# One expert layer's loop redistributed over the engines, and two attention layers written out with two batches alternating

## The diff under test

In the first expert layer, the hidden bias is no longer a second matmul; VectorE adds it into a new buffer `hb`, and clips from there. The output bias becomes a 97th row of w2, met by a row of ones in `hT`, and the scale is multiplied into w2 once before the loop. The eviction of a routed block moves from VectorE to ScalarE as a plain copy; the separate addition of a shared tile is one instruction less. The bias table is loaded on 128 partitions instead of one. In all expert layers the first group's rows are counted inside the loop over batches, before its last batch. The two attention layers are written out for their eight batches; each engine now interleaves the later steps of batch b-1 with the early steps of batch b, and the PSUM banks are laid out anew. The layer norm's count of batches per phase is adjusted for this.

```diff
@@ routed_experts: loads and the matmuls @@
+    K2 = R + 1 if swiglu else R
+    w2 = big[0:K2, N * PJ * F:N * PJ * F + N * FT * D].rearrange("p (e f d) -> p e f d", e=N, f=FT)
-        rows = 1 if swiglu else P
-        b1 = spare.lay([rows, N * PJ * F])
-        b2 = spare.lay([P, N * D])
+        b1 = spare.lay([P, N * PJ * F])
+        k.load(key, b1, k.W[key + "_b1"].partition_broadcast(P), before)
+        if swiglu:
+            k.load(key, big[R:K2, N * PJ * F:N * PJ * F + N * D], k.W[key + "_b2"].partition_broadcast(1))
...
             if swiglu:
-                eng.matmul(ps[:, hid_bank(i), 0:PJ * F], x, w, start=True, stop=False)
-                m = eng.matmul(ps[:, hid_bank(i), 0:PJ * F], k.all_ones[0:1, :],
-                               of(b1.rearrange("p (e f) -> p e f", e=N), e).rearrange("p a f -> p (a f)"), start=False, stop=True)
+                m = eng.matmul(ps[:, hid_bank(i), 0:PJ * F], x, w, start=True, stop=True)
...
                 route_logits(b - 1)
+            if b == GB + 2:
+                count(0)
         route_logits(B - 1)
-        for gr in range(2):
-            count(gr)
+        count(1)
@@ routed_experts: ScalarE @@
+        def evict_block(i):
...
+            eng.wait_ge(y, i + 1)
...
+            eng.copy(yb[:, ld % YSLOTS, c % NB % 4, :], ps[:, 6 + i % 2, 0:D]).then_inc(block_out, 1)
...
-            if 0 <= i + LEAD < n:
+            if not swiglu and 0 <= i + LEAD < n:
                 activate(i + LEAD)
             if 0 <= i < n:
                 copy_hidden(i)
+            if swiglu and 0 <= i - 1 and is_block(i - 1):
+                evict_block(i - 1)
+            if swiglu and 0 <= i + LEAD < n:
+                activate(i + LEAD)
@@ routed_experts: VectorE @@
                 eng.wait_ge(hid, i + 1)
...
+                eng.tensor_tensor(hb[:, i % 2, :], ps[:, hid_bank(i), 0:PJ * F],
+                                  of(b1.rearrange("p (e f) -> p e f", e=N), e).rearrange("p a f -> p (a f)"), ALU.add).then_inc(biased, 1)
+
+        def clip(i, e):
+            eng.wait_ge(biased, i + 1)
...
+                eng.tensor_scalar(dst[:, i % 2, :], hb[:, i % 2, p * F:(p + 1) * F], of(lim[:, 5], e)[:, 0, p:p + 1],
+                                  of(lim[:, 4], e)[:, 0, p:p + 1], ALU.max, ALU.min).then_inc(clipped, 1)
...
-                if swiglu:
-                    m = eng.scalar_tensor_tensor(to, out, of(half_scale, e), of(b2.rearrange("p (e d) -> p e d", e=N), e).rearrange("p a d -> p (a d)"),
-                                                 ALU.mult, ALU.add)
...
-            m = eng.tensor_tensor(up, up, s5[0:1, :, 2:3].to_broadcast([1, N, F]), ALU.add)
+            eng.tensor_tensor(up, up, s5[:, :, 2:3].to_broadcast([P, N, F]), ALU.add)
+            eng.memset(hT[R:K2].rearrange("p a f s -> p (a f s)"), 1.0)
...
+            m = eng.tensor_tensor(w2[0:R, :, 0, :], w2[0:R, :, 0, :], half_scale[0:R].unsqueeze(2).to_broadcast([R, N, D]), ALU.mult)
...
             if swiglu and 0 <= i + 1 < n:
                 glue(i + 1)
-            if 0 <= i - 1 < n:
-                evict(i - 1, experts_of.pop(i - 1))
+            if swiglu and 0 <= i + LEAD < n:
+                clip(i + LEAD, experts_of.pop(i + LEAD))
+            if swiglu and 0 <= i + 1 < n:
+                gate(i + 1)
+            if 0 <= i - 1 < n and not (swiglu and is_block(i - 1)):
+                evict(i - 1, experts_of.pop(i - 1, E))
@@ linear_attention: TensorE's order (the other engines likewise) @@
-        with eng.Fori(0, B // 2) as i:
-            for half in range(2):
-                batch(i * 2 + half, half)
+        for b in range(B + 1):
+            if b < B:
+                project(b, 0)
+            if b:
+                mix(b - 1)
+            if b < B:
+                project(b, 1)
+            if b:
+                project_out(b - 1)
+            if b < B:
+                project(b, 2)
+                turn(b, 0)
+            if b + 1 < B:
+                k.ln_transpose(eng, pos, b + 1, 1 - b % 2)
+            if b:
+                turn_back(b - 1)
+            if b < B:
+                turn(b, 1)
+                outer(b)
@@ window_attention: TensorE's order @@
+    scores = ps[:, 3:5, :].rearrange("p b c -> p (b c)")[:, 0:T3 * 2 * P].rearrange("p (t c) -> p t c", t=T3)
...
-        with eng.Fori(0, B // 2) as i:
-            for half in range(2):
-                batch(i * 2 + half, half)
+        for b in range(B + 1):
+            if b < B:
+                project(b)
+            if b:
+                turn(b - 1)
+            if b < B:
+                score(b)
+            if b + 1 < B:
+                transpose_next(b + 1)
+            if b:
+                mix(b - 1)
+            if b < B:
+                values(b)
```

More of the change, by code:

```diff
@@ L47 @@
 }
+UNROLLED = (L3A, L1A, )
 ROUTED = (L0F, L1F, L2F, L3F,)
@@ L737, in routed_experts @@
     if swiglu:
-        gc, uc, th, sg = (k.carve([P, 2, F]) for _ in range(4))
+        hb, gc, uc, th, sg = k.carve([P, 2, PJ * F]), *(k.carve([P, 2, F]) for _ in range(4))
         lim = k.carve([P, 6, N, 2])
         half_alpha, half_scale = k.carve([P, N]), k.carve([P, N])
-        ty = k.carve([P, 2, D])
     s = lambda name: k.phase_sem(f"{key}_{name}")
@@ L853, in output @@
             eng.wait_ge(hT_ready, i + 1)
-            if i > 1:
+            if swiglu and i > 1:
+                if is_block(i - 2):
+                    eng.wait_ge(block_out, ITEMS[i - 2][1] + 1)
+                else:
+                    eng.wait_ge(y_out, ITEMS[i - 2][1] + 1)
+            elif i > 1:
                 eng.wait_ge(y_out, i - 1)
@@ L918, in copy_hidden @@
                 eng.wait_ge(y, i - 1)
-            to, at_ = hT[:, i % 2].rearrange("p f s -> p (f s)"), ps[0:R, 5, 0:FT * P]
+            to, at_ = hT[0:R, i % 2].rearrange("p f s -> p (f s)"), ps[0:R, 5, 0:FT * P]
             (eng.activation(to, at_, ACT.Relu) if relu else eng.copy(to, at_)).then_inc(hT_ready, 1)
         eng.wait_ge(k.h_done, 8 * (pos + 1))
-        for b in range(B):
+        for b in range(GB + 2):
             xT_copy(b)
@@ L931, in act @@
             eng.activation(lim[:, 3], lim[:, 2], ACT.Ln, bias=1.0).then_inc(limits, 1)
-        for gr in range(2):
-            exponent(gr)
+        exponent(0)
+        for b in range(GB + 2, B):
+            xT_copy(b)
+        exponent(1)
         if swiglu:
@@ L1087, in evict @@
                 r = ROWS[t % T3]
[L1088 to L1094, removed]
+                eng.tensor_tensor(k.h[0:r, t, :], k.h[0:r, t, :], out[0:r], ALU.add).then_inc(y_out, 1)
         def combine(t):
@@ L1117, in dve @@
             eng.tensor_copy(lim[:, 0], s5[:, :, 3:5]).then_inc(limits, 1)
+            eng.tensor_scalar(half_scale, s5[:, :, 1], 0.5, None, ALU.mult).then_inc(scaled, 1)
         normalise(0)
@@ L1158, in dve @@
                 combine(waiting.pop(0))
[L1159 to L1162, removed]
+        if shared:
+            eng.wait_ge(y_out, 2 * GT if swiglu else n)
         for t in waiting:
@@ L1203, in store @@
         def store(ld):
-            eng.wait_ge(y_out, first + last_of(ld) + 1)
+            if swiglu:
+                eng.wait_ge(block_out, last_of(ld) + 1)
+            else:
+                eng.wait_ge(y_out, first + last_of(ld) + 1)
             eng.dma_start(rows_of(k.y_dram, ld), yb[:, ld % YSLOTS, 0:LOADS[ld][2], :]).then_inc(stored[ld % YSLOTS], 16)
@@ L1231, in linear_attention, with project, turn, outer @@
     last, last_relu, back, set_up, rstd = s("p"), s("p_relu"), s("p_turned"), s("set_up"), s("rstd")
+    base, used, h_base = k.ln_base[pos], 8 * k.ln_pos[pos], 8 * (pos + 1)
+    KVQ = (1, 2, 0)
     def pe(eng):
[L1234 to L1246, removed]
+        def project(b, n):
+            if n == 0:
+                eng.wait_ge(k.ln_xT, b + base + 1)
+            if b:
+                eng.wait_ge(relued, 3 * (b - 1) + n + 1)
+            m = eng.matmul(ps[:, n, 0:L], w[:, KVQ[n] * D:(KVQ[n] + 1) * D], k.xT[:, b % 2, 0:L], start=True, stop=True)
+            m.then_inc(projected, 1)
+        def turn(b, n):
+            eng.wait_ge(relued, 3 * b + n + 1)
+            if b:
+                eng.wait_ge(copied, 2 * (b - 1) + n + 1)
+            for t in range(T3):
+                m = eng.transpose(ps[0:ROWS[t], 3 + n, t * D:(t + 1) * D], xs[:, KVQ[n], t * P:t * P + ROWS[t]], k.ident[:])
+                if n == 0 and t == 0:
+                    m.then_inc(k.xT_used, 1)
+            m.then_inc(turned, 1)
+        def outer(b):
             eng.wait_ge(copied, 2 * b + 2)
+            if b:
+                eng.wait_ge(last_relu, b)
             for t in range(T3):
@@ L1269, in relu, with rectify @@
             return eng.activation(dst, src, ACT.Relu, bias=cols[:, 2, j:j + 1], scale=scale[:, j:j + 1])
-        def batch(b, half):
-            for j in range(3):
-                eng.wait_ge(projected, 3 * b + 1 + j)
+        def rectify(b, n):
+            eng.wait_ge(projected, 3 * b + n + 1)
```

(159 more changed lines are left out.)

163 lines of the change are left out of this document (91 added, 72 removed).

## The program it belongs to

```python
def swiglu5(h, alpha, gate_scale, up_shift, gate_clamp_raw, up_clamp_raw):
    g = jnp.clip(h[..., ::2], -gate_clamp, gate_clamp)
    u = jnp.clip(h[..., 1::2], -up_clamp, up_clamp)
    return g * jax.nn.sigmoid(g * alpha) * gate_scale * (u + up_shift)
...
# first expert layer: E = 16 experts, the best K = 2 of each row, hidden width I = 96
z = swiglu5(xf @ shared_w1 + shared_b1, ...) @ shared_w2 + shared_b2
w, idx = jax.lax.top_k(softmax(xf @ gate_w + gate_b), K)      # w then divided by its sum
te = swiglu5(einsum('nd,edh->enh', xf, expert_w1) + expert_b1, ...)
oe = einsum('enh,ehd->end', te, expert_w2) + expert_b2
h = h + einsum('ne,end->nd', cw, oe) + z
...
# second attention layer: each window of 128 sees itself and the window before
sim = einsum('bwid,bwjd->bwij', q, k2) * scale                # causal mask
h = h + (softmax(sim) @ v2) @ w_out.T + b_out
...
# fourth attention layer: no softmax, so k and v are multiplied first
q, k, v = relu(batchnorm(x @ w + b)) for each
h = h + lin_bn_relu(relu(q @ (k.T @ v) * 0.125))
```

## Where the time went without the edit

| | |
|---|---|
| median time of three runs | 2972.97 us |
| time of the profiled execution | 2977.57 us |
| span of the profiled execution | 2975.8 us |
| mean granted TensorE clock | 0.823 |
| TensorE matmuls busy | 2300.8 us (77%) |
| VectorE busy | 1371.9 us (46%) |
| ScalarE busy | 891.3 us (30%) |
| GpSimd busy | 656.3 us (22%) |

### One profiled run, no edit

How to read it: one execution, slowest core, us unless ns; L and a number is a source line. 1 busy time by engine, 2 the same in 40 slices (tenths; PEclk the granted TensorE clock), 3 DMA queues, 4 the chain that set the end, 5 groups by cost and what they waited for, 6 DMA issues and landing times.

```text
span 2975.8 us, 68014 instructions
## 1 busy us (share of the span) xinstructions
PE 2300.8 (77%) x24518; PEld 1712.5 (58%) x24518; DVE 1371.9 (46%) x4144; ACT 891.3 (30%) x2192; POOL 656.3 (22%) x649
## 2 busy tenths in 40 slices
PE   4888888888888865999373891889987599465796
PEld 2777777777777764666253671444443466332685
DVE  4556555565565546556454353332324233323434
ACT  3343343334433321222120330233131144121252
POOL 1211221121112214211313333000000502300534
PEclk6999999899999985555585895999998599765698
DMA  8000000000000003121300222000000112100132
GB/s 239 2 3 3 3 3 3 3 3 4 3 3 3 3 2 110 54 58 54 113 28 17 80 71 75 1 0 0 0 0 0 49 50 58 39 0 0 45 99 71
DMA packets 115706, 100.41 MB, mean 34 GB/s; under 512 B 15113, under 2 KB 106401, under 8 KB 114145
## 3 DMA queue, kind: packets, MB, share of 16 engines
q1 hardware_dynamic: 99010, 71.64, 7.9%
q0 software_dynamic: 16384, 24.47, 3.0%
HBM read 54.74 MB, written 41.20 MB: 32 GB/s over the span
## 4 chain that ended last, share of the span: by engine, by line
PE 53%; issue 20%; DVE 9%; POOL 7%; ACT 3%; DMA 2%; POOLq 1%; DVEq 0%; ACTq 0%; SPq 0%
PE psum L841 8%; PE psum L857 6%; PE psum L1554 5%; PE psum L1534 4%; PE psum L1885 4%; PE psum L849 4%; PE psum L837 3%; PE psum L1788 3%; POOL routed_x L1177 2%; PE psum L836 2%; PE psum L1563 2%; POOL scratch L1187 2%; PE psum L819 1%; POOL scratch L2268 1%; PE psum L798 1%
## 5 line engine op out<-in xcount | busy, mean ns | idle before, releaser
L1788 PE MATMUL psum<-w_l 64*64 64x64 f32 (+1 forms) x13824 | 498.5, 226 | 73.2 <-DVE w_l L2222 29.0
L1788 PEld LDWEIGHTS psum<-w_l 64*64 64x64 f32 x13824 | 461.4, 138 | 121.7 <-issue 104.2
L1187 POOL DMA_INDIRECT scratch<-routed_y,scratch x192 | 197.9, 1031 | 533.6 <-DMA routed_y<-scratch 350.0
L841 PE MATMUL psum<-w_l,scratch 128*128 x620 | 252.1, 521 | 0.8 <-ACT scratch L900 0.8
L857 PE MATMUL psum<-w_l,scratch 128*128 (+3 forms) x1540 | 248.8, 295 | 0.0
L1177 POOL DMA_INDIRECT routed_x<-scratch x192 | 199.8, 1041 | 157.7 <-DVE scratch L1018 100.4
L857 PEld LDWEIGHTS psum<-w_l,scratch 128*128 128x128 f32 (+1 forms) x1540 | 224.8, 213 | 0.6 <-ACT scratch L920 0.4
L1042 DVE TENSOR_TENSOR scratch<-scratch,psum 128x256 f32<-128x256 f32 (+1 forms) x148 | 78.8, 533 | 239.9 <-ACT scratch L907 239.5
L2055 ACT COPY w_l<-psum 128x512 f32<-128x512 f32 (+1 forms) x240 | 130.1, 542 | 182.8 <-PE psum L1788 182.5
L849 PEld LDWEIGHTS psum<-ident,scratch 128*128 128x128 f32 (+1 forms) x770 | 101.7, 143 | 120.0 <-issue 104.7
L1885 PE MATMUL psum<-scratch 128*128 128x128 f32 x768 | 124.2, 338 | 57.7 <-issue 24.3
(11 more groups left out here) (319 smaller groups left out, 4172.8 us busy)
## 6 DMA issues: line engine op xcount, KB each, us to landing
scratch<-routed_x SPq DMA_DIRECT2D x60, 256.0 KB, 3.2
routed_y<-scratch SPq DMA_DIRECT2D x60, 256.0 KB, 2.4
routed_x<-zeros SPq DMA_DIRECT2D x1, 4992.0 KB, 20.4
routed_y<-zeros SPq DMA_DIRECT2D x1, 4992.0 KB, 37.7
w_l<-in_l1f_w SPq DMA_DIRECT2D x2, 2048.0 KB, 14.0
w_l<-in_l2f_w SPq DMA_DIRECT2D x1, 4096.0 KB, 17.8
routed_x<-scratch POOLq DMA_INDIRECT x192, 2.3
scratch<-routed_y,scratch POOLq DMA_INDIRECT x192, 2.6
```

What stands on the lines that cost most here:

```text
L841: m = eng.matmul(ps[:, hid_bank(i, p), 0:F], x, w[:, p * F:(p + 1) * F], start=True, stop=True)
L1187: eng.indirect_dma_start(got[0:r, slot, c, :], None, k.y_dram, bass.IndirectOffsetOnAxis(at[0:r, gr, t % GT, c:c + 1], 0)).then_inc(k.gath ...
L1788: m = eng.matmul(out(p)[h], lhsT(p)[h], rhs(p)[h], start=start, stop=stop)
```

## Expected

The prediction took TensorE to bound the first expert layer's loop and the chain within a batch to hold window attention; 78 - 6 + 4 + 24 + 32 = 132 us saved, from 2973 to 2841 us, range 2795 to 2885.

## On the chip

Faster: a run takes 5.2% less time than it did.

The kernel after takes 2817.08 us, the median of four runs (2815.44 to 2820.78), against 2972.03 us before (also the median of four runs): a ratio of 0.9481, with a 95% interval from 0.9465 to 0.9498. That is 155 us less. The profiled execution took 2816.16 us with a span of 2814.6 us, and its mean granted TensorE clock is 0.854, where it was 0.823.

What follows compares the result with a forecast made beforehand.

Steps and rivals of the forecast that it cites:

- 78 us: First expert layer's loop: saving forecast from removing the bias matmul, 102 items x 0.76 us.
- The period of 1.8 us: First expert layer's loop: estimated time per item after the change, with in-order handoffs between engines, down from 2.56 us.
- The 6 us charged for set-up: Before the first expert layer's loop: cost of broadcasting the bias table to 128 partitions and scaling w2, 6 us together.
- The 4 us set for counting earlier: All expert layers: counting earlier moves TensorE work out of the first scatter's way, perhaps 1 us per layer, 4 us saved.
- 32 us were forecast: Linear attention: overlapped batches take 10.5 us plus a ramp instead of 15.0 us each, 32 us saved.
- at a clock that hardly moves: Linear attention: the 10.5 us per overlapped batch assumed TensorE's granted clock stays near 0.60.
- a faster clock: Linear attention: a clock rising with the fuller engine would add perhaps 20 us of saving, the low end of the range.
- 24 us were forecast: Window attention: two alternating batches bring 91 us near TensorE's own sum plus a ramp, about 67 us, 24 us saved.
- The route to a slower kernel: Whole kernel: loop at 2.8 us per item adds 24 us, attention saves nothing, set-up adds 6: 3003 us; slower, chance 0.03.

## Review

### Why the prediction came near, and which of its terms were off

**The whole.** The kernel after takes 2817.08 us; 2841 us was forecast, with a range from 2795 to 2885. The 155 us came in three phases: 64 us in the first expert layer, where TensorE no longer does a one-row bias matmul for each item, 61.5 us in linear attention and 32.4 us in window attention, where two batches overlap and TensorE's granted clock rose. The forecast named all three phases, but set the first too high (78 us, less 6 for the set-up) and the other two too low (32 and 24 us). That the sum was only 24 us off is in part luck, as these errors have opposite signs.

**First expert layer: TensorE was the bound, and its bias matmul the main cause.** The prediction read a loop in which TensorE is busy 260.17 of 261 us as bound by it. Two variants bear this out. The kernel before with the bias matmul alone left out brought the phase from 355.6 to 313.6 us, 42 of the 64 us. The kernel after with that matmul put back took 359.4 us in the phase, in one run, so nothing else in the change shortens this loop while the matmul is there.

**The other 22 us of this phase** need the new order on VectorE as well. With only the matmul gone from the kernel before, a routed block took 2.24 us and VectorE held the loop: in 180 us its clips waited 42.3 us for their own queue, and only 6.3 us for TensorE. In that gap, between the eviction and the clips, VectorE's queue does a lookup of the block's expert of its own. Its load takes 305 ns (median), and the clips begin 0.92 us after the load does:

```profile
L780 DVEq TENSOR_LOAD <-scratch x77: 300/305/578, 1193.5 to 1364.5; - x77
```

Over 180 us of the kernel after, VectorE waits 6.1 us for its queue and 38.5 us for TensorE, so the bound is back at TensorE. In these rows `PEld` is TensorE's weight load and `PE` its matmuls, which overlap; L840 is the product with w1, L1075 VectorE's addition of the bias (engine, line waited for: us in total, times, longest):

```profile
PEld psum L840 <- issue: 45.2, 77, 1.2
DVE scratch L1075 <- PE psum L840: 38.5, 67, 1.3
...
PE psum L840 <- issue: 14.1, 38, 0.8
...
DVE scratch L1075 <- issue: 6.1, 11, 1.1
```

Moving the eviction to ScalarE isn't what gave the 22 us: with the eviction back on VectorE, and the rest of the new order kept, the phase took 289.5 us, against 291.5. That leaves the bias addition ahead of the clips, with both products apart from each other, as the likely source; this is argued from the waits and was not run by itself. The clock was 0.51 with only the matmul gone and 0.61 in the kernel after, and no run parts its share from that of the order.

**The period of 1.8 us was too low.** The prediction took TensorE's remaining 1.63 us and added a little for handoffs, which gave 78 us. A routed block takes 2.04 us (the mean of the 77 steps between the blocks' first products on VectorE), a shared item, which looks nothing up, about 1.45, and the loop shrank by 63 us, from 255.3 to 192.1 us. The step missed instructions that aren't counted as busy: TensorE's queue reads the block's expert from SBUF into a register before the product with w1. Its parts, in the kernel after (line, queue, op: duration ns min/median/max):

```profile
L784 PEldq TENSOR_LOAD <-scratch x76: 297/303/632, 1193.0 to 1345.8; - x76
L784 PEldq FUSED_REGOPS  x76: 151/151/151, 1193.4 to 1346.2; - x76
L784 PEldq SEQ_ASSERT  x76: 18/18/18, 1193.6 to 1346.4; - x76
```

The same three stood there before, covered by the matmuls still running, the 0.94 us of the bias matmul among them. The next weights began 1.36 us (median) after the read began, where it is 0.86 us now, and the weight load of the product with w1 (L836 in the kernel before) stood idle for it only once in 239 us of the loop, for 0.4 us (the row below). In 180 us of the kernel after it did so 77 times, for 45.2 us, and the matmuls behind it for 14.1 us, about 0.18 us a block:

```profile
PEld psum L836 <- issue: 0.4, 1, 0.4
```

With TensorE's lookup taken out, and a fixed expert in its place, a block took 1.84 us and the kernel 2798.73 us. So the lookup, with a clock that rose from 0.61 to 0.86 when it went, was worth 0.2 us a block. What remained was no longer TensorE's work, 95.74 of 142 us, but VectorE's chain of additions, clips and products, with its own lookup in it: VectorE waited 24.7 us for its queue and 3.2 us for TensorE, while TensorE's matmuls stood idle 45.4 us for VectorE. That 1.84 us lies near the 1.8 us forecast is therefore not a success of its reasoning.

**The 6 us charged for set-up were not paid.** The loop's first product on VectorE starts 68.4 us after the phase's beginning, where it was 69.1. The prediction read 6.64 us of the old chain as the price of the broadcast. But VectorE's layer-norm statistics ran beside it, from 1114.88 to 1121.90 us, where the broadcast landed at 1121.92 us, so without it next to nothing would have been gained, and a larger one found cover; no DMA stands in the chain at this place any more. The scaling of w2 takes VectorE's time, but the first group's count now begins 33.0 us after the phase's beginning, where it was 34.8; that this made room for the scaling is likely, but not shown. In the chain after, the statistics (L982) and this count (L813) stand here:

```profile
1115.58 2.43 DVE scratch L982 x12
...
1119.14 2.33 DVE scratch L982 x12
...
1140.32 4.22 PE psum L813 x24
```

The 4 us set for counting earlier were about right: the other expert phases lost 1.8, 2.9 and 0.7 us, though the untouched third attention moved by 1.5 us too, so this sum isn't sharp.

**Linear attention: 32 us were forecast, 61.5 came, because the clock did not stay.** The prediction took TensorE's 9.8 us of busy time a batch as the floor, put the overlapped batch at 10.5 us "at a clock that hardly moves", and kept a faster clock for the low end of its range, at some 20 us. The overlap was right. The clock was the step that failed: TensorE's busy time came down to 47.10 us over the eight batches, about 5.9 us each, at a mean clock of 0.92, and a batch to 6.6 us. Before, TensorE was busy 84.72 of 119 us at a mean clock of 0.63, and stretches of a few us show the two levels (us, busy times of the engines, then the granted clock):

```profile
2617.00:2736.00 119.00, 84.72 (x224) 45.50 (x224) 32.74 (x146) 29.15 (x49) 6.80 (x8) 0.63 0.00 0
...
2627.00:2637.00 10.00, 7.79 (x15) 3.51 (x14) 1.75 (x10) 2.61 (x5) 0.85 (x1) 0.50 0.00 0
2639.00:2645.00 6.00, 3.35 (x16) 1.98 (x16) 1.18 (x5) 1.62 (x3) 0.00 (x0) 1.00 0.00 0
2653.00:2665.00 12.00, 9.40 (x21) 4.84 (x20) 2.04 (x11) 2.94 (x5) 0.85 (x1) 0.50 0.00 0
```

The granted clock went back and forth between 1.2 and 2.4 GHz all through this phase, while TensorE stopped several times per batch for VectorE and ScalarE. With the old order kept and these waits filled with matmuls whose results nobody reads, it went to 2.4 GHz and stayed; the phase took 104.2 us instead of 132.2, though TensorE had more to do. So by this route 28 us belong to the clock and the other 33 us to the overlap; the overlap at the slow clock was not measured. The Trainium skill tells in "TensorE: Matmul & The Clock Gate", section "HAM oscillation — how this bites in real kernels", of a matmul loop that waits for a DMA in each round, and whose TensorE falls back to its slow clock in every one. Here the waits are for VectorE and ScalarE, and the longest of the matmuls' is 1.5 us. What agrees is that with the waits filled the mean clock was 0.96, against 0.63.

**Window attention: 24 us were forecast, 32.4 came.** The overlap was right, and the size too low by the same step, the clock. The prediction took TensorE's 64.30 us of busy time, at a clock of 0.81, as the floor. At 0.93 the same work is 51.97 us. With the old order and filled waits the clock was 0.94 and the phase took 94.5 us instead of 104.7, so by this route 10 us are the clock's, and the other 22 us the overlap's.

**The route to a slower kernel** needed the loop's chain over bias, tanh, products and eviction to take 2.8 us per item, and nothing saved in the attention layers. A block of the kernel after took 2.04 us with that chain in it, and the attention layers saved 32.4 and 61.5 us.

### What to carry to other kernels

Price a matmul engine's busy time as work at a clock: when an overlap closes its idle stretches, take both the gap and the chance of the faster clock into the sum, and test it cheaply by filling the waits of the old order with matmuls that nobody reads. When a long instruction is taken off a saturated engine, look at what stood in that engine's queue behind its cover, register loads above all, since here it came out as the next gap. And where work is moved between engines together with a removal, undo each alone: here the removed matmul alone gave 42 of the 64 us, and the moved eviction none.

### What the runs showed of the hardware

- A TensorE that the profile shows as always busy isn't always granted its fast clock. With the bias matmul in place, TensorE was busy 202.00 of 202 us in the loop at a clock of 0.50, 1.2 GHz; before the change it stayed there for all of the loop. With less to do, 134.69 of 157 us, the clock was 0.61, and without the lookup, 95.74 of 142 us, it was 0.86. The Trainium skill, "TensorE: Matmul & The Clock Gate", section "What's actually happening", ties the clock to how busy TensorE has been recently, with the busy state at 2.4 GHz. For this loop the measurement says otherwise; what in it holds the clock down stays open.
- Matmuls of 128 x 128 by 128 columns on a constant, whose results are never read, were enough to bring the clock up: 0.63 to 0.96 in linear attention.
- Reading one expert's number from SBUF takes TensorE's queue 303 ns (median); register work of 151 ns and a check of 18 ns follow, and the next weights begin 0.86 us (median of 76) after the load did. None of it counts as busy. With the bias matmul gone, 14.1 us of it in 180 us of the loop reached the matmuls.
- Moving a 128 x 128 copy out of PSUM from VectorE to ScalarE changed nothing measurable (2817.08 against 2819.24 us), though VectorE was busy 119.62 of 156 us in the loop with it and 103.88 of 157 us without.
